# A three-stage layer on 8 cores: weight loads of the first projection in whole rows on two queues, and the causal linear attention with masked logarithms and one copy of the queries per head parity

## The chip, the cores and the metric

The kernel runs on 8 cores of one Trainium2 chip. Each core computes 4 of the 32 batches (4 x 32 rows, so 128 rows of 256 elements, one per partition), and the cores exchange nothing. The metric is the device time in microseconds of the slowest core. Engines are called PE (TensorE, the matmuls), ACT (ScalarE), DVE (VectorE), POOL (GpSimd) and SP (SyncE, which here only issues transfers).

## The reference, cut to what matters

```python
x = x + xattn(layernorm(x), ctx, ctx, Wq, bq, Wk, bk, Wv, bv, Wo, bo)   # 16 heads of 64, 257 keys
x = x + linear_attention(layernorm(x), Wq, Wk, Wv, Wo)                  # 16 heads of 16, causal
x = x + experts(layernorm(x), gate_w, w_gate, w_up, w_down, sw_gate, sw_up, sw_down)

# linear_attention, per head, q, k, v = rows of x @ W.T
qf, kf = softplus(q) + 1e-6, softplus(k) + 1e-6
for t: kv += outer(kf[t], v[t]); z += kf[t]
       out[t] = (qf[t] @ kv) / (qf[t] @ z + 1e-6)
```

The causal sum is computed as a masked product: scores kf.qf per head, times a triangle of ones, times the values with a column of ones added (that column gives the denominator). Softplus is computed as max(v, 0) + ln(1 + exp(-|v|)).

## The kernel before

All five engines have their program written out by hand, and semaphores order them; there is no scheduler. The order of the code is the order on each engine.

**Start.** SP loads x, then the query weights `wq` in two halves (one per half `kc` of the contraction, 512 KB each, so 4 KB of every 8 KB row), the key weights `wk` in two halves, then the contexts (`ct`, `cn`) and all later weights. ACT's queue loads the three small bias vectors into `bias_rows`. DVE normalizes x, PE transposes it (L935), then spreads the biases over the partitions (L944, 8 matmuls), then makes the queries (L955, 16 matmuls, `kc` outermost, so the first half of the weights is used before the second). `fold` (L972) multiplies the queries by the key weights and opens the cross-attention.

**Cross-attention.** Four batches in turn: scores (L986, L994), softmax on DVE and ACT, transposed probabilities (L1051), the product with the context (L921 to L923), then heads (L1038) and the output projection (L1089) into PSUM bank 4 (`O_BANK`).

**Linear attention.** `layernorm(1, ...)` reads the moments from PSUM, copies the rows to `x2` in SBUF (L703) and normalizes from that copy (`V.tensor_scalar(xn[:, w], rows[:, w], ...)`, L708). PE transposes (L935), makes queries and keys (L1102, `lin_made` 1 and 2) and values (L1106). Magnitude, exponential and logarithm run on ACT (L596, L601, L606), the rest of softplus on DVE (L812, L815, L819: `feat`). Since a head is 16 of the 128 partitions, DVE, ACT and POOL write 8 copies of each half of the query features, each masked to one head (`qx`, L806, L618, L497). Then 8 score matmuls over all 128 partitions (L1117), the causal mask on DVE (L829), numerators and denominators (L1127), division, output projection (L1140).

**Experts.** Ten chunks of 384 hidden columns (the last 64). Every chunk's weights are split in a high part (ACT, L507, `high`) and the rest (POOL, L478, `low`, three pieces per chunk), because PE multiplies them in a rounded type: gate and up (L1178, L1179, L1184), silu (L645), transposition (L1194), down (L921 to L923). The splits of chunks 0 to 2 run during cross-attention and the second layernorm, those of chunks 3, 4 and a third of 5 during the linear attention, the rest inside the expert loop, each started by ACT at a fixed point of PE's progress.

**Fillers.** PE's clock has two levels, and the code places `keep_warm(n, bank)` (L929: n matmuls 128x128 of the identity whose result nobody reads) where PE would otherwise wait:

```python
WARM = {"start": 9, "probs": 4, "norm": 10, "features": 7, "mask": 1, "halves": 1, "divide": 3, "copy": 2, "center": 4}
```

Of the kernel before, what the change touches and what calls it, by code (L numbers as in the profile page):

```python
# [23 lines left out]
F32R = mybir.dt.float32r  # L24
ALU = mybir.AluOpType
ACT = mybir.ActivationFunctionType
# [3 lines left out]
P = 128  # L30
D = 256
# [35 lines left out]
QX_COUNT = {"vector": (1, 2), "scalar": (1, 3), "pool": (1, 2)}  # L67
# [3 lines left out]
EPS = 1e-6  # L71
ROUTE_SCALE = 2.5
# [57 lines left out]
def build(nc, a, out):  # L130
    ctx = ExitStack()
    with ctx:
# [16 lines left out]
        of_head = sb("of_head", [P, LH // KC])  # L149
        zero = sb("zero", [P, 1])  # L150
# [56 lines left out]
        fm = sb("fm", [P, 2, KC, P])  # L207
        fa = sb("fa", [P, 3, 2 * KC * P])
        feat = sb("feat", [P, 2, KC, P])
        qx = [sb(f"qx{et}", [P, LH // KC, P]) for et in range(KC)]  # L210
# [47 lines left out]
        O_BANK, LIN_BANK, V_BANK = 4, (6, 3), 7  # L258
        SC_BANK, PV_BANK, Y_BANK = (0, 2), (1, 4), 3
# [7 lines left out]
        ld = {n: sem(f"{n}_loaded") for n in ("x", "bias", "wv", "wo", "lw")}  # L267
        wq_ld = [sem(f"query_weights_loaded{kc}") for kc in range(KC)]
        wk_ld = [sem(f"key_weights_loaded{g}") for g in range(2)]
# [50 lines left out]
        ln_f = sem("feature_log_ready")  # L320
        relu_done = sem("relu_done")
        v_ready = sem("values_ready")
        feat_ready = sem("features_ready")
        qx_ready = {e: sem(f"head_queries_ready_by_{e}") for e in QX_BY}
# [102 lines left out]
        def _(pool):  # L427
# [67 lines left out]
            pool.wait_ge(feat_ready, 1)  # L495
            for et, (lo, hi) in enumerate(QX_BY["pool"]):
                nc.gpsimd.tensor_tensor(qx[et][:, lo:hi], feat[:, 0, et, None, :].broadcast_to([P, hi - lo, P]),  # L497
                                        of_head[:, lo:hi, None].broadcast_to([P, hi - lo, P]), ALU.mult
                                        ).then_inc(qx_ready["pool"], 1)
# [781 lines left out]
```

## Time and profile before

| | |
|---|---|
| median of 3 runs | 124.39 us (122.82 to 131.31) |
| the profiled execution | 122.68 us |
| its span on the slowest core, core 6 | 120.8 us |
| spans of all cores | 117.4 to 120.8 us |
| PE busy on core 6 | 109.4 us, 91% |
| DVE, ACT, POOL busy | 50%, 51%, 67% |
| mean granted clock of PE, by core | 0.943 to 0.986 |

### The profile page before, as it was taken

How to read it: one execution, taken by the hardware profiler on the slowest of the kernel's cores; microseconds unless marked ns; L12 is line 12 of the kernel's file. 1: busy time of each engine (PE TensorE's matmuls, PEld its weight loads, DVE VectorE, ACT ScalarE, POOL GpSimd, SP SyncE). 2: the span in 40 equal slices, each digit the busy share in tenths (PEclk: the TensorE clock that was granted, in tenths of full speed). 3: DMA queues.
4: the chain of work that ended last, by engine and by line, in shares of the span. 5: the costliest groups of instructions: out<-in, count | busy, mean ns of one | idle time of the engine just before them, and what ended most of it. 6: DMA issues, size and time to landing. Idle time of an engine off the chain costs nothing.

```text
span 120.8 us, 2504 instructions; the slowest of 8 cores (117.4 to 120.8 us)
## 1 busy us (share of the span) xinstructions
PE 109.4 (91%) x974; PEld 100.3 (83%) x974; DVE 60.7 (50%) x170; ACT 61.5 (51%) x135; POOL 81.0 (67%) x72
## 2 busy tenths in 40 slices
PE   4939999997999999998994499898999999999991
PEld 4939998994989899896993398596999999999990
DVE  0520045879595968660229709656765322333331
ACT  2302006445386767656921047947357866665430
POOL 6700089999708979810999505899940999999900
PEclk9995589999999999999999557999999999999999
DMA  2899999999950001900898999400000391000001
GB/s 54 182 198 231 371 377 407 394 376 339 326 204 37 0 5 57 327 12 0 256 268 265 302 327 345 201 0 5 0 0 0 76 371 35 0 0 0 3 0 43
DMA packets 4811, 19.31 MB, mean 160 GB/s; under 512 B 704, under 2 KB 1600, under 8 KB 3264
## 3 DMA queue, kind: packets, MB, share of 16 engines
q1 hardware_dynamic: 4704, 19.15, 48.8%
q8 instruction: 7, 0.11, 0.4%
q14 instruction: 4, 0.03, 0.1%
q10 hardware_dynamic: 96, 0.01, 0.1%
HBM read 19.03 MB, written 0.13 MB: 159 GB/s over the span
## 4 chain that ended last, share of the span: by engine, by line
PE 78%; DVE 11%; DMA 5%; ACT 1%; issue 1%; ACTq 1%; DVEq 0%
PE ps L986 7%; PE ps L921 6%; PE ps L923 6%; PE ps L922 6%; PE ps L1178 6%; PE ps L1184 5%; PE ps L1179 5%; DMA bias_rows<-in_bv 5%; PE ps L955 5%; PE ps L972 4%; PE ps L1038 3%; PE ps L994 3%; PE ps L1051 3%; PE ps L1102 3%; PE ps L1089 3%; DVE xn L708 3%
## 5 line engine op out<-in xcount | busy, mean ns | idle before, releaser
L478 POOL TENSOR_TENSOR fw_l<-fw_raw,fw_h 128x768 fp32r<-128x768 f32 (+2 forms) x30 | 50.1, 1708 | 11.3 <-ACT fw_h L507 11.3
L507 ACT ACTIVATE fw_h<-fw_raw 128x768 fp32r<-128x768 f32 (+2 forms) x30 | 21.9, 789 | 0.0
L929 PE MATMUL ps<-ident 128*128 128x128 f32 x82 | 12.8, 311 | 1.6 <-POOL ident L430 1.6
L929 PEld LDWEIGHTS ps<-ident 128*128 128x128 f32 x82 | 12.1, 223 | 2.3 <-POOL ident L430 1.6
L895 DVE TENSOR_TENSOR hT_l<-ps,hT_h 128x384 fp32r<-128x384 f32 (+1 forms) x10 | 5.3, 530 | 17.0 <-ACT hT_h L507 17.0
L1178 PE MATMUL ps<-fw_h,x_h 128*128 128x384 f32 (+1 forms) x38 | 13.3, 351 | 0.2 <-ACT x_h L507 0.2
L1179 PE MATMUL ps<-fw_l,x_h 128*128 128x384 f32 (+1 forms) x38 | 12.6, 333 | 0.0
L448 POOL TENSOR_TENSOR ct_h<-ct,zero 128x516 fp32r<-128x516 f32 x4 | 4.2, 1048 | 9.8 <-DMA ct<-in_ctxT 9.8
L556 ACT ACTIVATE ps<-ps,mx 128x257 f32<-128x257 f32 x16 | 7.1, 444 | 5.1 <-DVE mx L760 5.1
L1184 PE MATMUL ps<-fw_h,x_l 128*128 128x384 f32 (+1 forms) x38 | 9.7, 336 | 0.0
L645 ACT ACTIVATE sg<-ps,lnt 128x384 f32<-128x384 f32 (+1 forms) x10 | 5.4, 555 | 7.8 <-PE ps L1184 7.6
L507 ACT ACTIVATE qu_h<-ps 128x512 fp32r<-128x512 f32 x8 | 4.2, 599 | 9.2 <-PE ps L972 9.2
L986 PE MATMUL ps<-ct_h,qu_h 128*128 128x258 f32 x32 | 8.7, 294 | 0.0
L986 PE MATMUL ps<-ct_l,qu_h 128*128 128x258 f32 x32 | 8.3, 282 | 0.0
L921 PE MATMUL ps<-fw_h,hT_h 128*128 128x256 f32 (+1 forms) x28 | 8.2, 293 | 0.0
L770 DVE TENSOR_SCALAR pr<-ps,rsum 128x256 f32<-128x256 f32 x16 | 7.7, 484 | 0.6
L922 PE MATMUL ps<-fw_l,hT_h 128*128 128x256 f32 (+1 forms) x28 | 7.9, 282 | 0.0
L923 PE MATMUL ps<-fw_h,hT_l 128*128 128x256 f32 (+1 forms) x28 | 7.9, 282 | 0.0
L775 DVE TENSOR_TENSOR pt_l<-ps,pt_h 128x512 fp32r<-128x512 f32 x8 | 5.4, 686 | 4.3 <-ACT pt_h L507 4.3
L1178 PEld LDWEIGHTS ps<-fw_h,x_h 128*128 128x128 f32 x38 | 7.2, 189 | 0.4 <-issue 0.4
L448 POOL TENSOR_TENSOR cn_h<-cn,zero 128x512 fp32r<-128x512 f32 x4 | 4.2, 1039 | 4.8 <-PE ps L923 4.7
L1179 PEld LDWEIGHTS ps<-fw_l,x_h 128*128 128x128 f32 x38 | 7.2, 189 | 0.0
(147 smaller groups left out, 260.3 us busy)
## 6 DMA issues: line engine op xcount, KB each, us to landing
fw_raw<-in_ffn SPq DMA_DIRECT2D x9, 1152.0 KB, 11.4
ct<-in_ctxT SPq DMA_DIRECT2D x4, 258.0 KB, 11.0
wq<-in_wqT SPq DMA_DIRECT2D x2, 512.0 KB, 6.8
wk<-in_wk SPq DMA_DIRECT2D x2, 512.0 KB, 11.7
cn<-in_ctx SPq DMA_DIRECT2D x4, 256.0 KB, 10.9
wv<-in_wvT SPq DMA_DIRECT2D x1, 1024.0 KB, 13.2
wo<-in_woT SPq DMA_DIRECT2D x1, 1024.0 KB, 16.8
lw<-in_lwT SPq DMA_DIRECT2D x1, 1024.0 KB, 18.8
```

The source lines that it names most:

```text
L448: nc.gpsimd.tensor_tensor(hi, raw, zero[:, 0:1, None].broadcast_to(list(raw.shape)), ALU.add).then_inc(done, 1)
L478: nc.gpsimd.tensor_tensor(fw_l[s][:, w], fw_raw[s][:, w], f32(fw_h[s][:, w]), ALU.subtract).then_inc(fw_low, 1)
L507: return nc.scalar.activation(dst, src, ACT.Identity)
L770: V.tensor_scalar(pr[b % 2][:, t, :], ps[:, t, 0:KT * P], rsum[:, b, t:t + 1], None, ALU.mult).then_inc(p_ready, 1)
L921: mm(dst, w[0], x[0], start=start, stop=False)
L922: mm(dst, w[0], x[1], start=False, stop=False)
L923: return mm(dst, w[1], x[0], start=False, stop=stop)
L929: mm(ps[:, bank, 0:P], ident[:], ident[:], start=True, stop=True)
L986: mm(ps[:, t, 0:NKP], qu_h[:, kc, b, t * P:(t + 1) * P], c[b % 2][:, kc, :], start=kc == 0 and c is ct_h, stop=False)
L1178: mm(dst, x3_h[:, kc, :], weights(fw_h, kc), start=kc == 0, stop=False)
L1179: mm(dst, x3_h[:, kc, :], weights(fw_l, kc), start=False, stop=False)
L1184: ins = mm(dst, x3_l[:, kc, :], weights(fw_h, kc), start=False, stop=kc == KC - 1)
```

## The change

Four things change. (1) The three bias vectors move from ACT's queue to SP's, ahead of `wk`; `wk` is one transfer of whole 8 KB rows, and `wq` is one transfer of whole rows on ACT's queue. PE runs 6 more fillers after the first transposition, waits for all of `wq`, makes the first half of the queries with `kc` innermost, spreads the biases, and makes the second half. (2) `layernorm(1)` normalizes straight from PSUM; the copy to `x2` comes later on DVE, and PE's fillers there become 2 long ones (512 columns, read from `lw`) and 4 short ones, in place of 10 short ones. (3) The features: the magnitude is a bitwise operation on DVE, `max(v, 0) + 1e-6` is written back into PSUM, and ACT takes the logarithm of `1 + parity * exp(-|v|)` twice for the queries. `parity` is 1 on the partitions of the even (or odd) heads, so one masked copy holds the 4 even heads of a half, and one the 4 odd ones: 2 copies in `qx`, both by DVE. A score matmul now covers one pair of heads (32 partitions) of one batch and one half, so there are 32 of them in place of 8, and they fill four PSUM banks. POOL and ACT no longer take part in `qx`. (4) PSUM banks are reassigned. No transfer of the expert weights changes its place or its wait.

```diff
-WARM = {"start": 9, "probs": 4, "norm": 10, "features": 7, "mask": 1, "halves": 1, "divide": 3, "copy": 2,
+WARM = {"start": 9, "weights": 6, "probs": 4, "norm": 4, "features": 4, "mask": 1, "halves": 1, "divide": 3, "copy": 2,
         "center": 4}
-QX_BY = {"vector": ((0, 4), (4, 8)), "scalar": ((7, 8), (2, 4)), "pool": ((4, 7), (0, 2))}
...
-        SC_BANK, PV_BANK, Y_BANK = (0, 2), (1, 4), 3
+        SC_BANK, PV_BANK, Y_BANK = (0, 1, 2, 3), (5, 4), 6
...
             sp.dma_start(x[:], a["x"]).then_inc(ld["x"], 16)
-            for kc in range(KC):
-                sp.dma_start(wq[:, kc], a["wqT"][:, kc]).then_inc(wq_ld[kc], 16)
-            for g in range(2):
-                w = slice(g * HP // 2, (g + 1) * HP // 2)
-                sp.dma_start(wk[:, w], a["wk"][:, w]).then_inc(wk_ld[g], 16)
+            for i, n in enumerate(("bq", "bk", "bv")):
+                sp.dma_start(bias_rows[:, i], a[n].rearrange("(g r) h -> g (r h)", r=BR)).then_inc(rows_ld, 16)
+            sp.dma_start(wk[:], a["wk"]).then_inc(ld["wk"], 16)
...
-            for i, n in enumerate(("bq", "bk", "bv")):
-                act.dma_start(bias_rows[:, i], a[n].rearrange("(g r) h -> g (r h)", r=BR)).then_inc(rows_ld, 16)
+            act.dma_start(wq[:], a["wqT"]).then_inc(ld["wq"], 16)
...
+            def query_log(odd):
+                act.wait_ge(fa_exp, 1)
+                nc.scalar.activation(fl[:, odd], fe[:, 0], ACT.Ln, bias=1.0, scale=parity[:, odd:odd + 1]
+                                     ).then_inc(ln_q, 1)
+
             feature_exp(0)
-            feature_log(0)
-            feature_abs(1)
+            query_log(0)
             feature_exp(1)
-            feature_log(1)
+            query_log(1)
+            act.wait_ge(fa_exp, 2)
+            nc.scalar.activation(fl[:, 2], fe[:, 1], ACT.Ln, bias=1.0).then_inc(ln_k, 1)
...
-            layernorm(1, ps[:, O_BANK, 0:D], x2[:])
+            layernorm(1, ps[:, O_BANK, 0:D])
             copy_rowsT(1)
...
+            def magnitude(j):
+                dve.wait_ge(lin_made, j + 1)
+                V.tensor_scalar(fa[:, j].bitcast(I32), made(j).bitcast(I32), SIGN_OFF, None, ALU.bitwise_and
+                                ).then_inc(fa_abs, 1)
+
+            def relu(j):
+
+                st.link(V.tensor_scalar(made(j), made(j), 0.0, EPS, ALU.max, ALU.add))
+
+            def head_queries(odd):
+                dve.wait_ge(ln_q, odd + 1)
+                V.scalar_tensor_tensor(qx[:, odd].rearrange("p k t -> p (k t)"), made(0), parity[:, odd:odd + 1],
+                                       fl[:, odd], ALU.mult, ALU.add).then_inc(qx_ready, 1)
+
+            magnitude(0)
+            magnitude(1)
+            relu(0)
+            head_queries(0)
+            relu(1)
             head_queries(1)
+            dve.wait_ge(ln_k, 1)
+            V.tensor_tensor(kf[:].rearrange("p k t -> p (k t)"), made(1), fl[:, 2], ALU.add).then_inc(kf_ready, 1)
+            V.tensor_copy(x2[:], ps[:, O_BANK, 0:D]).then_inc(rows_kept, 1)
...
+            def keep_warm_long(n, bank):
+
+                for _ in range(n):
+                    mm(ps[:, bank, :], ident[:], lw[:, 0].rearrange("p k d -> p (k d)"), start=True, stop=True)
...
+            keep_warm_long(1, 1)
             keep_warm(WARM["features"], 1)
-            pe.wait_ge(feat_ready, 2)
+            pe.wait_ge(qx_ready, 2)
+            pe.wait_ge(kf_ready, 1)
             for et in range(KC):
...
-                    ins = mm(ps[w, SC_BANK[et], 0:D], feat[:, 1, et, w], qx[et][:, :, w], start=True, stop=True)
-                ins.then_inc(sc_made, 1)
+                for g in range(P // T):
+                    pair = slice(T * g, T * g + T)
+                    for b in range(NB):
+                        w = slice(T * b, T * b + T)
+                        ins = mm(ps[w, SC_BANK[g], 2 * T * et:2 * T * (et + 1)], kf[pair, et, w], qx[pair, :, et, w],
+                                 start=True, stop=True)
+            ins.then_inc(sc_made, 1)
```

Where the work stands on the engines, at three places. First PE from its first instruction to the first `fold`; before:

```order
L929 MATMUL ps<-ident 128x128 [waits masks_steps]
L929 MATMUL ps<-ident 128x128 x8
L935 MATMUL ps<-ident,xn 128x128 [waits normalized_rows_ready] x2
L944 MATMUL ps<-bias_rows,spread 128x24 [waits masks_steps,bias_rows_loaded]
L944 MATMUL ps<-bias_rows,spread 128x24 x7
L955 MATMUL ps<-xT,wq 128x128 [waits query_weights_loaded0,rows_transposed_copied_by_vector,rows_transposed_copied_by_scalar]
L955 MATMUL ps<-xT,wq 128x128 x7
L955 MATMUL ps<-xT,wq 128x128 [waits query_weights_loaded1]
L955 MATMUL ps<-xT,wq 128x128 x7
L972 MATMUL ps<-q,wk 128x128 [waits queries_ready,key_weights_loaded0]
```

and in the changed kernel:

```order
L911 MATMUL ps<-ident 128x128 [waits masks_steps]
L911 MATMUL ps<-ident 128x128 x8
L922 MATMUL ps<-ident,xn 128x128 [waits normalized_rows_ready] x2
L911 MATMUL ps<-ident 128x128 x6
L944 MATMUL ps<-xT,wq 128x128 [waits wq_loaded,rows_transposed_copied_by_vector,rows_transposed_copied_by_scalar]
L944 MATMUL ps<-xT,wq 128x128 x7
L932 MATMUL ps<-bias_rows,spread 128x24 [waits masks_steps,bias_rows_loaded]
L932 MATMUL ps<-bias_rows,spread 128x24 x7
L944 MATMUL ps<-xT,wq 128x128 x8
L962 MATMUL ps<-q,wk 128x128 [waits queries_ready,wk_loaded]
```

Six fillers stand where the spreading of the biases stood, the first query matmul waits for the whole of `wq`, and the spreading is now in the middle of the queries.

Second DVE, from the roots of the second layernorm to the causal mask; before:

```order
L689 SCALAR_TENSOR_TENSOR lnt<-lnt 128x1 [waits dve_steps]
L708 TENSOR_SCALAR xn<-x_63,mv,lnt 128x128 [waits ln_root_ready]
L708 TENSOR_SCALAR xn<-x_63,mv,lnt 128x128
L714 COPY xT<-ps 128x128 [waits rows_transposed]
L812 TENSOR_SCALAR fm<-ps 128x256 [waits linear_features_made]
L815 TENSOR_SCALAR fm<-ps 128x256 [waits feature_magnitudes_ready]
L819 SCALAR_TENSOR_TENSOR feat<-fm,fa 128x256 [waits feature_log_ready,relu_done]
L806 TENSOR_TENSOR qx_108<-feat,of_head 128x512 [waits features_ready]
L819 SCALAR_TENSOR_TENSOR feat<-fm,fa 128x256 [waits feature_log_ready]
L806 TENSOR_TENSOR qx_109<-feat,of_head 128x512
L829 TENSOR_TENSOR am<-ps,causal 128x256 [waits linear_scores_made,masks_steps]
```

and in the changed kernel:

```order
L668 SCALAR_TENSOR_TENSOR lnt<-lnt 128x1 [waits dve_steps]
L683 TENSOR_SCALAR xn<-ps,mv,lnt 128x128 [waits ln_root_ready]
L683 TENSOR_SCALAR xn<-ps,mv,lnt 128x128
L689 COPY xT<-ps 128x128 [waits rows_transposed]
L784 TENSOR_SCALAR fa<-ps 128x256 [waits linear_features_made] x2
L789 TENSOR_SCALAR ps<-ps 128x256
L793 SCALAR_TENSOR_TENSOR qx<-ps,parity,fl 128x256 [waits query_feature_logs_ready,dve_steps]
L789 TENSOR_SCALAR ps<-ps 128x256
L793 SCALAR_TENSOR_TENSOR qx<-ps,parity,fl 128x256 [waits query_feature_logs_ready,dve_steps]
L803 TENSOR_TENSOR kf<-ps,fl 128x256 [waits key_feature_log_ready]
L804 COPY x_64<-ps 128x256
L808 TENSOR_TENSOR am<-ps,causal 128x256 [waits linear_scores_made,masks_steps]
```

The two normalizing instructions read PSUM in place of the SBUF copy, and of the feature instructions none has both of its large inputs in SBUF.

Third PE, from the second layernorm to the first numerators, in the changed kernel (before, 10 fillers L929 stood ahead of the transpositions, 7 ahead of the scores, and the scores were 4 and 4 matmuls 32x256):

```order
L916 MATMUL ps<-lw,ident 128x512 [waits lw_loaded]
L916 MATMUL ps<-lw,ident 128x512
L911 MATMUL ps<-ident 128x128 x4
L922 MATMUL ps<-ident,xn 128x128 [waits normalized_rows_ready] x2
L1093 MATMUL ps<-xT,lw 128x128 [waits rows_transposed_copied_by_scalar]
L1093 MATMUL ps<-xT,lw 128x128 [waits rows_transposed_copied_by_vector]
L1093 MATMUL ps<-xT,lw 128x128 x6
L1097 MATMUL ps<-lw,xT 128x256 x2
L916 MATMUL ps<-lw,ident 128x512
L911 MATMUL ps<-ident 128x128 x4
L1109 MATMUL ps<-qx,kf 32x64 [waits key_features_ready,head_queries_ready]
L1109 MATMUL ps<-qx,kf 32x64 x31
```

All 32 score matmuls now stand behind one wait, for both query copies and the key features, and the causal mask waits for the last of them.

## Rows read from the trace of the kernel before

**Rows 1.** Spans and mean granted clock by core, two cores

```profile
core 5: 117.4 us, clock 0.985
core 6: 120.8 us, clock 0.943
```

**Rows 2.** Chain of waits of core 6, in time: start us, us, what

```profile
1.71 6.21 DMA bias_rows<-in_bv
7.96 2.76 PE ps L944 x16
10.72 6.19 PE ps L955 x32
16.96 2.06 PE ps L972 x32
...
68.82 3.75 PE ps L1102 x16
```

**Rows 3.** Windows of core 6: us; busy of PE, PEld, DVE, ACT, POOL; PEclk, DMA share, GB/s

```profile
8.00:9.00 1.00, 1.00 (x9) 1.00 (x10) 0.00 (x0) 0.00 (x0) 0.00 (x0) 0.96 0.85 131
11.00:12.00 1.00, 1.00 (x6) 1.00 (x6) 0.00 (x0) 0.41 (x2) 0.00 (x0) 0.50 1.05 326
...
67.00:68.00 1.00, 0.00 (x0) 0.00 (x0) 1.00 (x1) 0.23 (x1) 1.00 (x1) 0.50 1.08 313
```

**Rows 4.** Tile wq: its issues, and time from issue to landing of the halves

```profile
L377 SPq DMA_DIRECT2D wq<-in_wqT x2: 421/422/424, 1.2 to 1.7; - x2
...
DMA to landing us min/median/max: 5.5/6.8/8.1
```

**Rows 5.** Tile wk: time from issue to landing of the two halves

```profile
DMA to landing us min/median/max: 11.3/11.7/12.1
```

**Rows 6.** Timeline of core 6, the start: start us, us, engine, line, operation

```profile
1.58 4.13 PE L929 MATMUL ps<-ident 128*128 128x128 f32 x18 [1.58 <-POOL ident L430]
2.17 1.58 SPq L380 DMA_DIRECT2D wk<-in_wk  x2
3.32 0.43 DVE L678 BATCH_NORM_STATS2 stats<-x 128x6 f32<-128x256 f32 x1 [3.32 <-DMA x<-in_x]
```

**Rows 7.** Timeline of core 6, the second layernorm, with POOL beside it

```profile
57.55 10.66 POOL L478 TENSOR_TENSOR fw_l<-fw_raw,fw_h 128x768 fp32r<-128x768 f32 x6 [5.79 <-ACT fw_h L507]
62.41 2.39 PE L929 MATMUL ps<-ident 128*128 128x128 f32 x20
64.74 3.55 DVE L708 TENSOR_SCALAR xn<-x,mv,lnt 128x128 f32<-128x128 f32 x2
```

**Rows 8.** Timeline of core 6, the third layernorm: PSUM input while POOL works

```profile
83.11 0.61 DVE L846 TENSOR_SCALAR xn<-ps,mv 128x128 f32<-128x128 f32 x2
```

**Rows 9.** Timeline of core 5, queries and keys of the linear attention

```profile
66.15 1.83 PE L1102 MATMUL ps<-xT,lw 128*128 128x128 f32 x14 [0.15 <-DVE xT L714]
67.81 1.03 PE L1106 MATMUL ps<-lw,xT 128*128 128x256 f32 x4
```

**Rows 10.** Timeline of core 6, features to numerators

```profile
71.31 0.42 ACT L601 ACTIVATE fa<-fa 128x256 f32<-128x256 f32 x1
...
72.60 0.42 DVE L812 TENSOR_SCALAR fm<-ps 128x256 f32<-128x256 f32 x1 [3.45 <-PE ps L1102]
...
75.43 1.10 DVE L806 TENSOR_TENSOR qx<-feat,of_head 128x512 f32<-128x512 f32 x1
...
76.58 0.64 PE L1117 MATMUL ps<-qx,feat 128*32 128x256 f32 x8 [0.36 <-DVE qx L806]
...
77.57 0.73 PE L1127 MATMUL ps<-vaug,am 32*32 32x18 f32 x64
```

**Rows 11.** Timeline of core 5, the expert loop's opening

```profile
80.77 1.77 DVE L689 SCALAR_TENSOR_TENSOR lnt<-lnt 128x1 f32<-128x1 f32 x1
...
85.67 0.44 PE L1178 MATMUL ps<-fw_h,x_h 128*128 128x384 f32 x1 [0.48 <-ACT sg L645]
```

**Rows 12.** Timeline of core 6, POOL in the expert loop

```profile
93.48 21.42 POOL L478 TENSOR_TENSOR fw_l<-fw_raw,fw_h 128x768 fp32r<-128x768 f32 x14 [4.58 <-ACT fw_h L507]
```

More of the change, by code:

```diff
@@ L71 @@
 EPS = 1e-6
+SIGN_OFF = 0x7FFFFFFF
 ROUTE_SCALE = 2.5
@@ L206, in build @@
         place["at"] = PROBS
[L207 to L210, printed above, removed]
+        fa = sb("fa", [P, 2, KC * P])
+        fe = sb("fe", [P, 2, KC * P])
+        fl = sb("fl", [P, 3, KC * P])
+        kf = sb("kf", [P, KC, P])
+        qx = sb("qx", [P, 2, KC, P])
         am = sb("am", [P, KC, LH // KC, T])
@@ L264, in f32 @@
             return ap.bitcast(F32)
-        ld = {n: sem(f"{n}_loaded") for n in ("x", "bias", "wv", "wo", "lw")}
-        wq_ld = [sem(f"query_weights_loaded{kc}") for kc in range(KC)]
-        wk_ld = [sem(f"key_weights_loaded{g}") for g in range(2)]
+        ld = {n: sem(f"{n}_loaded") for n in ("x", "bias", "wq", "wk", "wv", "wo", "lw")}
         rows_ld = sem("bias_rows_loaded")
@@ L493, in _ @@
                 low(c)
[L495 to L499, printed above, removed]
             for c in range(3, CHUNKS):
@@ L697, in halves, with layernorm @@
                 return [slice(kc * P, (kc + 1) * P) for kc in range(KC)]
-            def layernorm(n, rows, keep=None):
+            def layernorm(n, rows):
                 moments(n, rows)
                 half_variance(n)
-                if keep is not None:
-                    V.tensor_copy(keep, rows).then_inc(rows_kept, 1)
-                    dve.wait_ge(rows_kept, n)
-                    rows = keep
                 inverse_root(n)
@@ L726, in _ @@
             dve.wait_ge(masks, IDENT)
-            st.add(V.tensor_reduce(of_head[:], ident[:].rearrange("p (h c) -> p h c", c=LD), AX.X, ALU.add))
+            st.link(V.tensor_reduce(of_head[:], ident[:].rearrange("p (h c) -> p h c", c=LD), AX.X, ALU.add))
+            st.add(V.tensor_reduce(parity[:], of_head[:].rearrange("p (g c) -> p c g", c=2), AX.X, ALU.add))
             V.memset(bkd[:], 0.0).then_inc(bkd_ready, 1)
@@ L811, in _, with made @@
-            dve.wait_ge(lin_made, 2)
-            V.tensor_scalar(fm[:, 1], bank3(LIN_BANK[1], 4)[:, 0:KC], 0.0, None, ALU.max).then_inc(relu_done, 1)
-            dve.wait_ge(fa_abs, 1)
-            V.tensor_scalar(fm[:, 0], bank3(LIN_BANK[0], 4)[:, 0:KC], 0.0, None, ALU.max).then_inc(relu_done, 1)
-            dve.wait_ge(relu_done, 2)
-            for j in range(2):
-                dve.wait_ge(ln_f, j + 1)
-                V.scalar_tensor_tensor(feat[:, j].rearrange("p k t -> p (k t)"),
-                                       fm[:, j].rearrange("p k t -> p (k t)"), EPS, fa[:, 2, j * D:(j + 1) * D],
-                                       ALU.add, ALU.add).then_inc(feat_ready, 1)
-                if j == 0:
-                    dve.wait_ge(feat_ready, 1)
-                    head_queries(0)
+            def made(j):
+                return ps[:, LIN_BANK[j], 0:D]
```

94 lines of the change are left out of this document (39 added, 55 removed).

## The prediction

> **What bounds the kernel now.** I first read the spans by core [rows 1]: the slowest, core 6, has the lowest mean clock of PE, 0.943, and core 5 with 0.985 is 3.4 us shorter. So where the clock falls matters to the metric. Then the chain of waits in time [rows 2]. From 1.71 to 7.9 us it waits for the last of three 4 KB bias loads. Then PE alone holds it through the start (L944, L955, fold at 16.96), and PE holds the cross-attention too. The next piece that is not PE at work is the second layernorm. From 68.82 on it is queries and keys, features, scores, and then the expert loop, again PE. The reader should see that POOL, although 67% busy, is no link of the chain.
>
> The windows say which of this PE work ran at 1.2 GHz [rows 3]: the stretch at 11 us, while the queries were made, and the one at 67 us, after PE had idled through most of the layernorm. The 32 passes of L955 took 6.19 us, 0.19 each [rows 2]; at 2.4 GHz a pass of the same width takes 2.39/20 = 0.12 us [rows 7].
>
> The layernorm itself is the odd place [rows 7]. Its two normalizing instructions took 3.55 us. The same pair with its input in PSUM took 0.61 us, with POOL busy beside it too [rows 8]. In the slow pair the input is the SBUF copy `x2`, and POOL's six splits of 1.78 us each run back to back from 57.55 to 68.21; the pair ends at 68.29, right behind one of POOL's ends (57.55 + 6 x 1.78 = 68.2), its first half right behind the one before. So DVE waits for POOL there, 1.5 us per half.
>
> **The change part by part. 1. The layernorm.** The input becomes PSUM: 3.55 becomes 0.61, which is 2.94 off the chain; the copy to `x2` (0.42 us) lay beside ACT's work and moves to DVE's time during the scores, so it costs nothing there while the scores take over 0.45 us. New cover on PE: 4 short fillers are 8 passes of 0.12, 0.96 us; 2 long ones have the columns of 8 short ones, 1.92 us. Together 2.88 us, from 62.41 to 65.29 [rows 7], while the first half of the rows is ready at 64.74 + 0.31 = 65.05. So the fillers now end last and give 0.2 back. **Gain 2.75 us.** Bounds: 2.94 if long fillers are cheaper by column, 2.0 if DVE's pair still meets POOL once for half a split.
>
> **2. The clock of queries and keys.** PE no longer has the hole between 64.8 and 68.3, in which it was idle but for one transposition. I expect it to stay at 2.4 GHz. Core 5, whose clock did not fall, took 1.83 us for 14 of the passes [rows 9], 2.09 for 16; core 6 took 3.75 [rows 2]. **Gain 1.66 us**, from zero (the clock falls all the same) to 1.7.
>
> **3. Features.** Before, from the keys made (68.82 + 3.75 = 72.57) to the first numerators (77.57) [rows 2, 10]: 5.00 us. Now DVE runs, after the keys are made, magnitude(1), relu(0), head queries(0), relu(1), head queries(1), key features: six instructions of 256 columns. The nearest row, also reading PSUM, is 0.42 us [rows 10], with 0.04 between them 2.76 us. ACT meanwhile has exponential, log, exponential, log, log at 0.42 [rows 10]; its first pair is done before DVE needs it, the last log at about 1.8, the key features start at 2.3, so ACT is not late. None of these DVE instructions has both large inputs in SBUF, so I give them no wait for POOL. PE in the same 2.76 us has the values (1.03 [rows 9]), one long filler (0.96) and 4 short ones (0.96): 2.95. PE is 0.15 late; the fillers decide the start, at 2.95. Then 32 score matmuls, 64 passes. No row has this shape. The nearest from below is the numerators: 64 passes of 18 columns in 0.73 us [rows 10]. From above: 64 columns are half a short filler's 128, so 0.06 us a pass and 3.8 us if nothing overlaps. The old scores, 8 passes of 256 columns in 0.64 us [rows 10], are 0.08 a pass, where 256 columns alone would need 0.24: three at a time. By that ratio 3.8 us become 1.3, and the numerators' floor is 0.73; I take 1.0, nearer the numerators, whose matmuls are as small. Then the first half of the mask, 0.41 + 0.05. Sum 2.95 + 1.0 + 0.46 = 4.4 against 5.0. **Gain 0.6 us** (2.2 us lost at the upper bound, 0.9 gained at the lower).
>
> Here the Trainium skill speaks against the change. The rows say only that passes on different column groups of PE ran about three at a time. The skill's page "TensorE: Matmul & The Clock Gate", section "The mechanism" of its part on packing small matmuls, says that a weight load goes under a running matmul only if it sits on another group of rows; in the new loop four matmuls in turn share their row group. By the rule the scores would go towards their upper bound, by the rows towards 1 us.
>
> What the score wait holds back: the mask of the first half used to overlap the second half's scores; that loss is in the sum. POOL is freed of 2 copies (it waited for them with all its later splits queued behind), and ACT drops two magnitudes and three masked copies and gains one logarithm ahead of its next splits; so the splits of chunks 3 to 5 start no later than before relative to PE.
>
> **4. The start.** It is the open part. Removed from the chain: the wait for the last bias load, 7.9 us [rows 2]. Added: one wait for all of `wq`. Before, the halves were issued at 1.2 and 1.7 us and landed 5.5 and 8.1 us later [rows 4], so at 6.7 and 9.8, ahead of `wk` in one queue. Now `wk` (issued about 2.5: 1.2 and three bias loads of 0.42, by the issue time in [rows 4]) flows beside it. From below: x, `wq` and `wk` are 2.23 MB; at the 326 GB/s of [rows 3] they need 6.8 us and are all in at about 9.5, `wq` possibly at 7. From above: at the old rate both land together where `wk` landed, at about 2.6 + 12.1 = 14.7, its two issues beginning at 2.17 and taking 1.58 [rows 5, 6]. Whether whole rows lift the rate above the 131 GB/s seen while half rows were read [rows 3] no row decides. I take 9.5 for `wq`, near the old landing of its second half. x (DVE starts at 3.32 [rows 6]) may come a microsecond later beside `wq`; the fillers and the wait for `wq` hide that.
>
> From there PE has 32 passes and the spreading. At 2.4 GHz: 3.84 plus half of 2.76, 5.2 us, fold at 14.7. At 1.2 GHz: as before, 6.19 + 2.76 = 9.0, fold at 18.5. The 9 start fillers took 4.13 us, 0.23 a pass [rows 6], so PE is slow there; six more fillers fill 1.4 us of the hole up to 9.5 and leave about 2, as long a hole as the one ahead of L944 (5.7 to 7.96 with two transpositions in it [rows 2, 6]), behind which the clock fell. So I expect part of this stretch at the low clock: fold at 16.2 against 16.96. **Gain 0.7 us** (2.3 gained to 1.5 lost with `wq` at 9.5). `wk` is used only at the fold, and neither `ct` nor POOL's splits of it are in the chain before, so I cost them at nothing; if `wk` lands after the fold could start, the fold waits, which is rival (a). Nothing in the cross-attention changes; it moves as a block.
>
> **5. Experts.** Same work. The last 14 splits on POOL run from 93.48 to 114.90 without a gap [rows 12], and their start is released by ACT behind PE's second chunk (the code's `HIGH_AFTER`), so they move along with PE. One thing can be lost: core 5 had a step on a single column in the third layernorm take 1.77 us and PE idle 0.48 for it [rows 11]; a new phase between POOL and DVE can cost core 6 that 0.5 as well.
>
> **Sum.** 2.75 + 1.66 + 0.6 + 0.7 = 5.7 us off core 6's profiled execution of 122.68 (span 120.8): 117.0. Core 5 would get 3.4 plus its share of the start, and end near 114 in span, so core 6's kind of core stays the slowest. The median shown, 124.39, is of three runs that spread widely; I forecast against the profiled 122.68, as the lowest run, 122.82, lies beside it. I predict 117.0 us.
>
> **The rivals.**
> (a) `wq` waits for `wk`. The two streams share the rate, and the slow rate was not due to half rows. At 12.5 us for `wq` and 8 us of half-slow work the fold starts at 20.5, 3.5 later than before: 117.0 + 0.7 + 3.5 = 121.2. With `wq` at 14.7 and 9.0 us it starts at 23.7: 124.4, slower than before. This decides against the change from a fold at 22.0, so from `wq` landing at about 13. For it: the DMA share was 0.85 at 131 GB/s [rows 3], so the engines were not idle. Against: the first half was in at 6.7. The skill's page "DMA: Bandwidth & Descriptors", section "Issuing engines are not separate DMA queues", says that transfers from two engines interleave on the same DMA engines and only issue time is saved; by that the second queue makes `wq` later, as this rival has it. Chance 0.12, of which a third is the far end, where a low clock reaching into the fold would add what is missing to 2% above before.
> (b) The clock falls in the linear attention all the same. Queries and keys cost 1.66 more, the values 1.0 (twice 1.03), the fillers behind them 1.9: 117.0 + 4.6 = 121.6 at worst, 119.3 if it falls half way. Against: PE has no hole over 0.4 us there. Chance 0.08.
> (c) The score matmuls do not overlap: 3.8 instead of 1.0 us, 119.8. Chance 0.10.
> (d) `wq` comes at 7 to 8 and the clock holds: fold at 12.5 to 14, 114 to 115.5. The holes on PE would be under 1 us. Chance 0.15.
> The forecast, 115.5 to 118.5, has 0.55.
>
> **How the numbers follow.** The range leaves out the far end of (a) and half of (b) and (d): 114.3 to 120.6. A measurement of this kernel can tell about 2%, here 2.5 us. Faster by more (under 120.2): the forecast, (c), (d) and half of (b), 0.84. Within 2%: most of (a), half of (b), 0.12. Slower: 0.04.
>
> **What would show it.** The pair of normalizing instructions at about 0.6 us with POOL busy; PEclk 1.00 from the output projection to the experts; queries and keys in about 2.1 us; 4.4 us from keys to numerators, with the score group at 1.0 (0.7 to 1.3); `wq` landing near 9.5 and fold near 16. The prediction is wrong if the landing of `wq` passes 12, if DVE's new instructions still stretch beside POOL, or if the expert loop is longer than before.

## The result, and the profile after

The changed kernel took 124.52 us (median of 20 runs, 123.43 to 135.04), the kernel before 124.77 (20 runs). The ratio of after to before is 1.0104, with a 95% interval of 1.0062 to 1.0147: one per cent slower, inside the 2% that count as no change. The medians are over all executions, while every ratio here leaves out those in which the cores of one die show a lower clock or which took over 1.5% longer than the fastest of their kernel, and so the two point different ways. I had forecast 117.0 with a range of 114.3 to 120.6. The profiled execution took 125.42 us. Its cores spread over 3.0 us, about as far as those of before (3.4, [rows 1]), but from 120.7 up, where the slowest before took 120.8; core 2 is the slowest, core 4 the fastest.

```profile
core 2: 123.7 us, clock 0.971
core 4: 120.7 us, clock 0.970
```

The start, core 2 (timeline: start us, us, engine, line, operation, and in brackets the idle time before it and what ended it; then the landing time of `wq`):

```profile
0.80 0.40 ACTq L516 DMA_DIRECT2D wq<-in_wqT  x1
0.81 0.38 SPq L375 DMA_DIRECT2D x<-in_x  x1
...
3.49 0.42 SPq L378 DMA_DIRECT2D wk<-in_wk  x1
...
7.67 0.43 DVE L657 BATCH_NORM_STATS2 stats<-x 128x6 f32<-128x256 f32 x1 [7.67 <-DMA x<-in_x]
```
```profile
DMA to landing us min/median/max: 8.5/8.5/8.5
```

`wq` landed at 0.80 + 8.5 = 9.3 us, where I had put it (9.5); on the other cores it was in at 7.3 to 9.0. But x, 128 KB, came at 7.67 instead of 3.32 [rows 6], and at 5.9 to 7.8 on the other cores. The chain of waits shows what stood behind it:

```profile
0.81 6.84 DMA x<-in_x
9.88 0.73 PE ps L922 x2
10.61 2.56 PE ps L911 x12
13.17 2.26 PE ps L944 x16
15.43 1.89 PE ps L932 x16
17.32 1.98 PE ps L944 x16
19.30 1.99 PE ps L962 x32
```

The first link is now x. The six new fillers, meant for the wait for `wq`, run from 10.6 to 13.2, when `wq` has long been in. Behind them PE works at the high clock: the queries take 2.26 + 1.98 us for 32 passes, where L955 took 6.19 [rows 2]. The fold starts at 19.3 against 16.96.

The second layernorm to the experts, core 2, DVE and then PE:

```profile
64.90 0.43 DVE L657 BATCH_NORM_STATS2 stats<-ps 128x6 f32<-128x256 f32 x1 [3.22 <-PE ps L1079]
...
67.02 0.73 DVE L683 TENSOR_SCALAR xn<-ps,mv,lnt 128x128 f32<-128x128 f32 x2
```
```profile
68.18 2.16 PE L1093 MATMUL ps<-xT,lw 128*128 128x128 f32 x16
...
73.00 0.84 PE L1109 MATMUL ps<-qx,kf 32*32 32x64 f32 x64
73.78 0.49 PE L911 MATMUL ps<-ident 128*128 128x128 f32 x2
74.52 0.72 PE L1120 MATMUL ps<-vaug,am 32*32 32x18 f32 x64 [0.26 <-DVE am L808]
75.17 0.70 PE L1127 MATMUL ps<-x,ident 128*128 128x256 f32 x2
75.71 0.38 PE L911 MATMUL ps<-ident 128*128 128x128 f32 x2
76.02 0.37 PE L1120 MATMUL ps<-vaug,am 32*32 32x18 f32 x23
79.80 0.77 PE L1120 MATMUL ps<-vaug,am 32*32 32x18 f32 x41 [3.40 <-issue]
...
83.22 1.91 PE L1134 MATMUL ps<-lw,oT 128*128 128x256 f32 x4
...
87.05 0.41 PE L1172 MATMUL ps<-fw_h,x_h 128*128 128x384 f32 x1 [0.20 <-ACT x_h L500]
```

Up to 76.4 this is the forecast: the layernorm pair at 0.73 us [rows 7: 3.55], queries and keys in 2.16 [rows 2: 3.75], the score group in 0.84. Then PE stands still for 3.40 us between the 23rd and the 24th matmul of one loop. The stall has no releaser ("issue": the engine waited for nothing that the profile shows). It is on all eight cores, 2.8 to 3.6 us long, at the same place, behind the first 1446 instructions of PE (weight loads and matmuls, counted in order of time). In the kernel before nothing of the kind stood in the numerators [rows 10]; the longest such wait, behind 1444 instructions, was 0.3 us. Behind the stall the clock is low, here 0.63 and on the other cores 0.66 to 0.81, in the windows (as in [rows 3], with PEclk ahead of the DMA share):

```profile
67.00:76.00 9.00, 8.64 (x171) 6.86 (x169) 5.56 (x16) 6.19 (x12) 6.46 (x4) 1.00 0.99 300
76.00:79.00 3.00, 0.39 (x24) 0.27 (x23) 0.03 (x1) 0.00 (x0) 3.00 (x3) 0.98 0.95 389
79.00:88.00 9.00, 8.01 (x74) 7.24 (x74) 3.89 (x26) 2.77 (x7) 6.49 (x4) 0.63 0.05 20
```

From 67 to 79 us the DMA engines are all but full: first with the rest of chunks 4 and 5 (landed at 70.4 and 74.1), then with chunks 6 and 7, whose loads are issued once the output projection is made (64.9) and whose last packet ends at 81.0. The DMA queues name one more user. Of the window 73 to 77.2 us, and then of 77.2 to 79 (queue, kind: packets, MB, share of the engines):

```profile
q1 hardware_dynamic: 173, 1.39, 98.2%
```
```profile
q1 hardware_dynamic: 80, 0.72, 95.9%
q8 instruction: 1, 0.02, 3.2%
```

The record of one 16 KB packet of kind "instruction" begins at 77.5, and PE goes on 2.3 us later (2.3 to 2.5 on all eight cores). The record does not name the engine that the packet is for; that it is PE's I infer from this timing. As a mark of PE's progress I take its 1152nd instruction, behind which such a packet follows in every kernel here. On core 2 it follows after 4.4 us (3.8 to 4.7 on the eight cores); in the kernel before, on core 6, after 1.4 us (1.4 to 1.9), at 78.0, when the chunk loads had just drained (77.6).

So core 2 carries, beside core 6 of before, three losses: 2.3 us at the start, the stall, and the low clock behind it. From the end of the stall (79.80) to the experts (87.05) it took 7.25 us; a core at the high clock, shown below under "Loads held", takes 4.93 for the same stretch (77.18 to 82.11), 2.3 less. Its span is 2.9 us longer than core 6's; the sum is drawn up further below. It compares two single executions, and these lie further apart than the kernels do: this one is 0.9 us above its kernel's median, the one before 2.1 below.

### The profile page after: what moved, and what is told of

It is laid out like the page before. It is cut to its first block, busy times and chain, and to the rows that moved or that the text cites. A ratio compares the mean times of both kernels' runs of the same rounds, so it can differ in the third digit from the quotient of the medians.

```text
span 123.7 us, 2592 instructions; the slowest of 8 cores (120.7 to 123.7 us)
## 1 busy us (share of the span) xinstructions
PE 110.2 (89%) x1022; PEld 100.3 (81%) x1022; DVE 57.2 (46%) x172; ACT 60.1 (49%) x131; POOL 78.7 (64%) x70
## 4 chain that ended last, share of the span: by engine, by line
PE 83%; DMA 6%; DVE 4%; issue 4%; ACT 1%; DVEq 0%; ACTq 0%
PE ps L911 7%; PE ps L976 6%; PE ps L903 6%; PE ps L905 6%; PE ps L904 6%; DMA x<-in_x 6%; PE ps L1172 5%; PE ps L1178 5%; PE ps L1173 5%; PE ps L944 3%; PE ps L1028 3%; PE ps L962 3%; PE ps L984 3%; PE ps L1041 3%; PE ps L1079 3%
## 5 line engine op out<-in xcount | busy, mean ns | idle before, releaser
L476 POOL TENSOR_TENSOR fw_l<-fw_raw,fw_h 128x768 fp32r<-128x768 f32 (+2 forms) x30 | 50.0, 1700 | 19.7 <-ACT fw_h L500 19.7
L911 PEld LDWEIGHTS ps<-ident 128*128 128x128 f32 x76 | 14.3, 274 | 2.9 <-POOL ident L428 1.6
L911 PE MATMUL ps<-ident 128*128 128x128 f32 x76 | 15.2, 364 | 1.6 <-POOL ident L428 1.6
L877 DVE TENSOR_TENSOR hT_l<-ps,hT_h 128x384 fp32r<-128x384 f32 (+1 forms) x10 | 5.3, 531 | 17.1 <-ACT hT_h L500 17.0
L1173 PE MATMUL ps<-fw_l,x_h 128*128 128x384 f32 (+1 forms) x38 | 12.6, 334 | 0.0
L446 POOL TENSOR_TENSOR ct_h<-ct,zero 128x516 fp32r<-128x516 f32 x4 | 4.2, 1044 | 11.5 <-DMA ct<-in_ctxT 7.6
L1178 PEld LDWEIGHTS ps<-fw_h,x_l 128*128 128x128 f32 x38 | 6.8, 188 | 0.0
```

The source lines that it names most:

```text
L446: nc.gpsimd.tensor_tensor(hi, raw, zero[:, 0:1, None].broadcast_to(list(raw.shape)), ALU.add).then_inc(done, 1)
L476: nc.gpsimd.tensor_tensor(fw_l[s][:, w], fw_raw[s][:, w], f32(fw_h[s][:, w]), ALU.subtract).then_inc(fw_low, 1)
L911: mm(ps[:, bank, 0:P], ident[:], ident[:], start=True, stop=True)
L1173: mm(dst, x3_h[:, kc, :], weights(fw_l, kc), start=False, stop=False)
L1178: ins = mm(dst, x3_l[:, kc, :], weights(fw_h, kc), start=False, stop=kc == KC - 1)
```

## The experiments

Two theories were tested. **F**: PE's instructions come in blocks by DMA; the block that PE needs in the numerators stands behind the rows of chunk 6 and 7, and PE runs dry. **S**: x stands behind `wq`'s large rows, issued at the same moment on another queue. Ratios are against the kernel before in the same job, with 95% intervals.

**Only the start.** The kernel before, with these lines of the changed one, the six fillers and the new order of spreading and queries:

```diff
-            for kc in range(KC):
-                sp.dma_start(wq[:, kc], ...)        # then wk in two halves
+            for i, n in enumerate(("bq", "bk", "bv")):
+                sp.dma_start(bias_rows[:, i], ...)
+            sp.dma_start(wk[:], a["wk"])
...
+            act.dma_start(wq[:], a["wqT"])          # the biases' place before
```

> The kernel before with only the start of the changed one: wq in whole rows from ScalarE's queue, the bias rows and wk in whole rows from SyncE's, six fillers ahead of the queries, the spreading of the biases between their halves. Layernorm, features and scores are the old ones. Theory S (x's small rows stand behind wq's large ones in the DMA engines, then the fillers stand ahead of the queries at the low clock): the first statistics start near 7 us instead of 3.3, the fold near 19 instead of 17.0, and the kernel is 2.0 to 2.5 us slower than the one before. Rival: the start costs nothing by itself, since the chip moves the whole program and the difference belongs to the chip at hand; then within 0.7 us. Theory F (instruction fetch): no idle PE of over 1 us in the numerators, as in the kernel before, since PE's burst of short matmuls there is the old one.

Measured: 127.54 us, ratio 1.0284 [1.0136, 1.0432]. Statistics at 4.4 to 7.3 us, fold at 14.2 to 19.6 by core. The x that comes late is there with the start alone. The time is 3.5 us up by the ratio, more than S said, but not all of it is the start's: the stall was not quite absent, 0.6 to 1.2 us on seven cores and 2.0 on one, so F's line for this kernel was too low.

**Only the attention.** The changed kernel with the start of before (the diff above, backwards).

> The changed kernel with the start of the one before (x, wq in two halves and wk in two halves from SyncE's queue, biases from ScalarE's, spreading ahead of the queries, no fillers ahead of them). Theory S: statistics at 3.3 us, fold at 17.0, everything up to the output projection as before. The layernorm pair at 0.7 us, queries and keys in 2.1 to 2.2, numerators begun 4.2 us after the keys. Theory F: PE still idles 2.8 to 3.6 us in the middle of the numerators, at the same instruction of PE, or six instructions later in its order (the fillers are gone). Sum by both: 5.2 gained, 3.4 and about 1.4 of a lower clock behind it lost, so 0.4 to 1.5 us faster than before. Rival to F (the stall hangs on when the program reaches that place in the stream of the start's transfers, so a start that is 2.3 us earlier misses it): no stall, 4 to 5 us faster than before.

Measured: 124.71 us, ratio 1.0102 [1.0002, 1.0203]. The stall is there on every core, 2.6 to 3.6 us. Core 1:

```profile
75.94 0.48 PE L1122 MATMUL ps<-vaug,am 32*32 32x18 f32 x35
80.00 0.62 PE L1122 MATMUL ps<-vaug,am 32*32 32x18 f32 x29 [3.58 <-issue]
```

The break sits behind 35 matmuls of the loop instead of 23. The six fillers that are gone were 24 of PE's instructions, 12 matmul passes with their weight loads: the stall keeps its count in PE's stream, 1446, and moves 12 matmuls further into the loop. A wait for a buffer or a semaphore would have stayed at its matmul. The time was a miss: I expected a gain of 0.4 to 1.5 us. The old start let me down, with the fold at 14.0 to 19.2 us. On the four cores where it came last (17.4 to 19.2) the biases' landing ended an idle time of 1.9 to 3.0 us, and the queries behind it took 6.4 to 6.5 us, about as in [rows 2]. On the two cores with the shortest such idle time, 0.5 and 1.0 us, they took 5.5 and 5.4. Core 1 again:

```profile
9.17 3.60 PE L936 MATMUL ps<-bias_rows,spread 16*128 16x24 f32 x16 [2.62 <-DMA bias_rows<-in_bv]
12.70 6.38 PE L947 MATMUL ps<-xT,wq 128*128 128x128 f32 x32
19.13 1.13 PE L964 MATMUL ps<-q,wk 64*128 64x128 f32 x15
```

**x first.** One line in the changed kernel, ahead of ScalarE's issue of `wq`:

```diff
+            act.wait_ge(ld["x"], 16)
             act.dma_start(wq[:], a["wqT"]).then_inc(ld["wq"], 16)
```

> The changed kernel with one wait more: ScalarE issues wq only once x has landed. Theory S: statistics back at 3.0 to 3.7 us. wq is issued at about 3 instead of 0.8 and lands at 10 to 11.5; the fillers are done by then (start fillers 5.8, transposes about 6.5, six fillers about 8), so the queries start at 10 to 11.5 and the fold comes at 16.5 to 18.0: 1.3 to 2.7 us faster than the changed kernel. Rival (x is late through the shared rate of all transfers, not through wq's place ahead of it): statistics still after 5 us. Rival (the fold is set by wk, landing near 12.4, and by the low clock, not by x): fold still at 18.5 or later. The stall in the numerators stays at 2.8 to 3.6 us.

Measured: 131.71 us, ratio 1.0662 [1.0488, 1.0836]. x was back at 2.8 to 3.0 us, as S says; the rest was wrong. `wq`, issued at 2.9 and now sharing the engines with `wk` and the contexts, took 10.7 us. PE stood idle for 5.74 us, and the clock was at its lower level behind that (core 2; columns as above):

```profile
8.00:13.00 5.00, 0.01 (x1) 0.00 (x0) 0.00 (x0) 0.00 (x0) 0.00 (x0) 0.98 0.96 268
13.00:21.00 8.00, 7.25 (x33) 7.00 (x33) 0.00 (x0) 0.00 (x0) 4.60 (x4) 0.50 0.85 148
```

The fold came at 24.7. So in the changed kernel the late x had one good side: the fillers came to stand right ahead of the queries, and there the queries ran at the high clock.

**Loads held.** The changed kernel, with the loads of chunks 6 and 7 issued later; on core 2 of the changed kernel ACT first splits chunk 6 at 98.2 us.

```diff
                 elif c == 6:
-                    sp.wait_ge(o_made, 1)
+                    sp.wait_ge(y_made, 1)
```

> The changed kernel with the loads of the chunks 6 and 7 held back until the linear attention's output is made, behind the numerators, instead of the cross-attention's output. They are needed after 100 us. Theory F (PE's instruction fetch waits behind chunk rows in the DMA engines while PE runs through its short matmuls): the fetch comes about 1 us after PE's 1152nd instruction instead of 4 us, the idle time of 3.4 us in the numerators shrinks to 0 to 0.8, the clock behind it stays up, and the kernel is 3.5 to 5 us faster than the changed one. Rival (PE runs through 256 short matmul instructions faster than any fetch can follow): the idle time stays over 2.5 us and the time within 1 us of the changed kernel's. Rival (the stall is a wait on PSUM or on a semaphore that the profile doesn't show): as the second.

Measured: 120.65 us, ratio 0.9741 [0.9623, 0.9859], 3.9 us under the changed kernel. The stall is at most 0.6 us, the clock 1.000 on seven cores of eight. Core 4, the slowest, PE, and its DMA queues from 73 to 75 us:

```profile
76.47 0.37 PE L1120 MATMUL ps<-vaug,am 32*32 32x18 f32 x23
77.18 0.53 PE L1120 MATMUL ps<-vaug,am 32*32 32x18 f32 x41 [0.33 <-issue]
...
79.16 1.03 PE L1134 MATMUL ps<-lw,oT 128*128 128x256 f32 x4
...
82.11 0.41 PE L1172 MATMUL ps<-fw_h,x_h 128*128 128x384 f32 x1 [0.20 <-ACT x_h L500]
```
```profile
q8 instruction: 1, 0.02, 3.9%
```

The instruction packet, alone on the engines, is at 74.5, 1.0 us after PE's 1152nd instruction (0.9 to 1.6 on the eight cores), and PE stops at 76.8, to go on at 77.18. From the second layernorm's statistics (65.34) to the experts this core takes 16.8 us; core 6 of before took 84.31 - 62.61 = 21.7. The difference, 4.9 us, lies near the sum of my parts 1 to 3, 5.0. The held loads landed at 86.7 and 89.5, and chunk 6 is first used at 93.6.

**The same hold in the kernel before** (the diff above, nothing else).

> The kernel before with nothing changed but the loads of chunks 6 and 7, held until the linear attention's output is made. Theory F: the kernel before hardly waited for a fetch there (idle PE of 0.3 us in the numerators), so holding the loads is worth 0 to 0.5 us: ratio 0.995 to 1.0. Rival (the loads slow the linear attention in other ways as well, by SBUF traffic or power, and holding them would have helped any kernel as much): ratio 0.98 or less.

Measured: ratio 1.0025 [0.9893, 1.0158]. Holding the loads by itself is worth nothing that this interval can tell. The 3.9 us are there in the changed kernel only.

**One load held** (chunk 7 alone waits for `y_made`).

> The changed kernel with only chunk 7's load held until the linear attention's output is made; chunk 6's is issued at the cross-attention's output as before. 1.15 MB of 2.3 are left in the way. Theory F: chunk 6 drains about 3.5 us earlier than chunk 7 did (73.5 to 77 us instead of 77 to 81), so the fetch is late on those cores alone where it drains after PE's 1152nd instruction (72 to 74 us): idle time in the numerators between 0.3 and 2.5 us, differing by core, and 1 to 4 us gained on the changed kernel. Rival (what matters is that the queue is free at all): either 3.4 us as in the changed kernel or the 0.2 to 0.8 us of both loads held.

Measured: ratio 0.9878 [0.9634, 1.0121], with the profiled execution at 121.59. The interval decides nothing; the trace does: idle times of 0.4 to 1.8 us by core, between the at most 0.6 of both held and the 2.8 to 3.6 of none.

**F turned round.** The kernel before, with its loads of chunk 6 and 7 issued later, so that they cross the fetch:

```diff
                 elif c == 6:
-                    sp.wait_ge(o_made, 1)
+                    sp.wait_ge(lin_made, 2)
```

> The kernel before, with the loads of the chunks 6 and 7 issued later: at the keys made (68.8 + 3.8 = 72.6 us) instead of at the cross-attention's output. Nothing else is changed, and its scores and their PE instructions are the old ones. Theory F turned round: the load now runs from 74 to 81 us across the fetch, which in the kernel before came 1.4 us after PE's 1152nd instruction with the engines free; it comes 3 to 5 us after it, and PE idles 1 to 3.5 us in or near the numerators, where it idled 0.3: 1 to 3.5 us slower than before, ratio 1.01 to 1.03. Rival (the stall belongs to the new scores' many short matmuls, and the loads only add to it): idle time under 0.8 us, ratio 0.995 to 1.005.

Measured: ratio 1.0349 [1.0241, 1.0458]. All eight cores have the stall, 1.3 to 3.6 us, behind 1444 instructions, and the packet now begins 3.0 to 5.5 us after the 1152nd. Core 3:

```profile
80.11 0.73 PE L1127 MATMUL ps<-vaug,am 32*32 32x18 f32 x64
80.78 0.94 PE L929 MATMUL ps<-ident 128*128 128x128 f32 x6
85.31 0.44 PE L935 MATMUL ps<-ident,o 128*128 128x128 f32 x2 [3.60 <-issue]
```

The old scores with their few instructions stall as well, once the loads are in the way. The rival that blames the new scores is out. F is shown from both sides: taking the loads out of the packet's way all but removes the stall, and putting them there makes one.

**The old start with the loads held.** The changed attention, the start of before, the hold.

> The changed linear attention with the start of the kernel before and the two chunk loads held. In the kernel with both loads held and the new start, the fold came at 16.7 to 19.7 us on the eight cores; in the one with the old start alone and the changed attention at 14.0 to 19.2. Theory S (x behind wq's rows costs the start 2.3 us): slowest core's fold at 17 to 19, so 0.5 to 2.5 us faster than with the new start: 118 to 120 us. Rival (the old start falls to the low clock in the queries as often as x is late in the new one): within 0.5 us of it.

Measured: 120.41 us, ratio 0.9762 [0.9664, 0.9860], the same as with the new start (0.9741). The rival won. Most cores fold early here (13.9 to 15.4 on five of them, where the new start has 16.7 to 19.7), but the metric is the slowest core, and there the queries fell to the low clock: fold at 19.1 against 19.7. The two starts have different faults, and within these intervals they cost the slowest core the same. With early loads it is the same picture (1.0102 with the old start, 1.0104 with the new). Only "Only the start" has the new one dearer, so what it costs the metric stays open between nothing and about 3 us.

**One queue.** SyncE issues x, `wq`, `wk`, in whole rows; ScalarE the biases; fillers, order of the queries and the hold as they are.

```diff
-            for i, n in enumerate(("bq", "bk", "bv")):
-                sp.dma_start(bias_rows[:, i], ...)
+            sp.dma_start(wq[:], a["wqT"]).then_inc(ld["wq"], 16)
             sp.dma_start(wk[:], a["wk"]).then_inc(ld["wk"], 16)
...
-            act.dma_start(wq[:], a["wqT"]).then_inc(ld["wq"], 16)
+            for i, n in enumerate(("bq", "bk", "bv")):
+                act.dma_start(bias_rows[:, i], ...)
```

> The changed kernel with the two chunk loads held and the start's transfers in one queue: SyncE issues x, then wq in whole rows, then wk in whole rows; ScalarE issues the three bias loads as before. Fillers and the order of the queries are those of the changed kernel. Theory S (order in the DMA engines decides): statistics at 3.0 to 3.7 us; wq, with nothing but x ahead of it and wk behind, lands at 7 to 9; six fillers end near 8; the queries start at 8 to 9.5 after a hole under 1.5 us, at the high clock; fold at 13 to 15.5 on all cores instead of 16.7 to 19.7, and 2.5 to 4 us faster than with the two queues: 116.5 to 118 us. Rival (whole rows alone are slow, or wk beside wq is not the matter): wq lands at 10 or later and the fold stays over 17.

> The fastest version so far once more, for its interval: changed linear attention, loads of chunks 6 and 7 held, and x, wq and wk in whole rows from one queue. Seen before: 116.45 to 117.63 us in its undisturbed runs, fold at 13.8 to 15.8. Expected the same, 116 to 118 us, ratio 0.93 to 0.96. Rival (that reading was luck of the chip at hand): ratio over 0.97.

Measured: ratio 0.9476 [0.9302, 0.9650], and the second time, with more runs, 0.9404 [0.9291, 0.9517]; these five executions took 116.45 to 117.91 us. The other ten of the fifteen took 126 to 127 us. The start of core 6, the slowest, in the second profile:

```profile
3.87 0.43 DVE L657 BATCH_NORM_STATS2 stats<-x 128x6 f32<-128x256 f32 x1 [3.87 <-DMA x<-in_x]
...
6.61 1.59 PE L911 MATMUL ps<-ident 128*128 128x128 f32 x12
...
9.87 2.02 PE L944 MATMUL ps<-xT,wq 128*128 128x128 f32 x16 [1.68 <-DMA wq<-in_wqT]
11.83 1.96 PE L932 MATMUL ps<-bias_rows,spread 16*128 16x24 f32 x16
```

`wq` landed at 9.7, no sooner than from its own queue (9.3) or as the second half before (9.8). What is gained is x at 3.9 (3.1 to 4.0 on the eight cores), the fillers where PE waits for `wq`, and the high clock behind them: fold at 13.7 to 15.8 on all cores.

**One queue, loads early.** The same start, without the hold.

> The changed kernel with x, wq and wk in whole rows from one queue, chunk loads as early as in the changed kernel. Theory F and theory S together: fold at 13.8 to 15.8 as in the version with both edits, statistics at 3 to 4; but PE idle for 2.8 to 3.6 us in the numerators and a low clock for some us behind it, so 3.5 to 5 us slower than with the loads held: 120 to 122 us, 1 to 3.5 us faster than before. Rival (with the start 4 us earlier, the loads, which hang on PE's progress, are no longer in the way of the fetch): stall under 1.5 us, 117 to 118.5 us.

Measured: 122.24 us, ratio 0.9719 [0.9617, 0.9820]. The stall is 3.2 to 4.3 us on all cores, although the fold came 2 to 6 us earlier than in the changed kernel: the loads hang on PE's progress and move along. Within the intervals, of about one per cent each, the two faults add up. By the ratios, one queue is worth 3.9% with early loads (1.0104 to 0.9719) and 3.0% with held ones (0.9741 to 0.944, the mean of the two readings); the hold is worth 3.6% with two queues and 2.8% with one.

**`wk` on the second queue.** As the one-queue version, but ScalarE issues `wk` first and then the biases.

> As the fastest version, but wk in whole rows goes from ScalarE's queue, issued there first, ahead of the three bias loads, while SyncE issues x and then wq. It asks whether any large transfer on a second queue, issued at the moment of x, pushes x back. Theory S: x's small rows again stand behind large rows issued at the same moment: statistics at 5.5 to 8 us, wq, sharing the DMA engines with wk, lands at 11 to 13, fold at 17 to 20, and 3 to 4.5 us slower than with one queue. Rival (x was late only through wq's issue on a queue that was served first, or through the three bias loads between x and wk): statistics at 3 to 4, and the fold with them at 14 to 16.

Measured: 120.67 us in the profiled execution, and 120.67 to 131.14 over all six; there is no interval. Statistics at 5.2 to 7.3 us, queries from 11.3 to 12.6, fold at 17.1 to 19.5, as S says. x, first in its own queue, was late beside either matrix, 1 MB in 8 KB rows, that another queue issued at the same moment. How the engines divide their time between two queues no run here shows.

## Why the prediction was wrong

- **Part 1, layernorm: right.** 0.73 us for the pair (forecast 0.61), POOL busy beside it. The fillers end at 67.5, beside the pair.
- **Part 2, clock: right up to the numerators.** PEclk is 1.00 from 67 to 76 us, queries and keys take 2.16 us (forecast 2.09). "PEclk 1.00 from the output projection to the experts" failed behind the stall, at 0.63.
- **Part 3, features: right in its own terms.** 4.2 us from the keys made (68.18 + 2.16 = 70.34) to the numerators (74.52), forecast 4.4; the score group 0.84, forecast 1.0. Rival (c) is out: 64 passes of 64 columns took 13 ns each, so the rule on row groups that the prediction cites, from the Trainium skill's page "TensorE: Matmul & The Clock Gate", section "The mechanism", does not set their price here. From the statistics to the first numerators parts 1 to 3 gained 5.3 us (77.57 - 62.61 = 14.96 before, 74.52 - 64.90 = 9.62 after); 4.9 are left of it at the experts where the loads are held and the stall is 0.33.
- **Part 4, start: the step that failed first** is "x may come a microsecond later beside `wq`; the fillers and the wait for `wq` hide that". x came 4.3 us later. Behind it stand 2.2 us of layernorm, two transpositions and six fillers, 5.5 us in all, so x sets the queries' start at 13.2, 3.9 after `wq`. There was little to hide it in: with x at 3.32 the same 5.5 us end at 8.8, half a microsecond ahead of `wq`. I had given the six fillers 1.4 us, the price of the high clock, beside my own 0.23 us a pass for this stretch, by which 12 passes are 2.8; they took 2.56. The high clock of the queries gave back part of the loss. Size: 0.7 us of gain forecast, 2.3 of loss between these two profiles. I had taken core 6's fold at 16.96 as the old start's value, when it ranges up to 19.2 in the runs with that start. The Trainium skill's page "DMA: Bandwidth & Descriptors", section "Issuing engines are not separate DMA queues", says that transfers of different issuers interleave on the same engines. The trace agrees (x at 7.67 instead of 3.32); I applied it to `wq` against `wk`, and not to the small transfer that everything waits for.
- **The missing term: the stall.** No part and no rival held it. I costed the gain of parts 1 to 3 as if PE's instructions were always there, and what lies between the first numerators and the experts had no term at all. The change let PE reach its 1446th instruction sooner after the output projection, on which the loads hang: on core 2 some 11.5 us after it, with the loads running to 81.0; on core 6 of before 18 us after it, with the loads in by 77.6. The time saved was spent waiting for the transfer that had been hidden in it. Of the mechanism the Trainium skill's page "Runtime: NRT & Kernel Launch", section "Instruction fetch mechanics", says that instructions come in 16 KiB blocks of 256 by DMA while the block before is executed, at a cost that is mostly hidden. The trace agrees on the size of the packet; "mostly hidden" holds for the kernel before and not for the changed one (3.40 us).
- **The sum.** I forecast 5.7 us off. Measured, core 2 against core 6 of before: 4.9 gained by parts 1 to 3 (the value where the stall is 0.33), then lost 2.3 at the start, 3.1 for the stall (3.40 instead of 0.33) and 2.3 for the clock behind it: 2.8 lost, where the spans differ by 2.9. Against the forecast that is 3.0 us at the start, 3.1 for the stall and 2.3 for the clock, 8.4 in all, as 125.42 is above 117.0. No case of mine held two of these losses together, so the result lies outside the range. Its lower end was off as well: rival (d), a fold at 12.5 to 14, gives 113.3 to 114.8 by my own sum, not 114 to 115.5. With both faults removed, one queue and the loads held, the kernel took 116.45 to 117.91 us, about what was forecast for the change; but that is another start than the one I costed, and its fold comes 0.5 to 2.5 us before my 16.2.

## What to carry to other kernels

When a change makes a dense run of short PE instructions faster, ask where its next instruction blocks come from: an idle time with the releaser "issue", at the same instruction count on every core, beside full DMA engines, points to such a transfer, and holding back bulk loads that are needed late took it from 2.8 to 3.6 us down to at most 0.6 here. Look where the first small input of a program lands when a second queue starts a large transfer at the same moment: here it came 2.2 to 4.8 us later, and the cure was one queue with the small input first. Read the start from the slowest core of several profiles, and with it how long PE idles there and which clock follows: with the old start and the new attention four cores idled 1.9 to 3.0 us for the biases, and their fold came 3 to 5 us after the earliest core's.

## What the runs showed that I had not expected

- With no load in the way (core 4 with the loads held) the instruction packet begins 1.0 us after PE's 1152nd instruction, and PE goes on 2.6 us after that (2.2 to 2.9 on the seven cores that stop). PE had work for 3.3 us from that instruction on, so the packet was only just hidden even then.
- The stall costs twice: on core 2 its 3.4 us, and 2.3 more with a PEclk of 0.63 in the 9 us behind it. On the other cores the clock fell less, and the medians of the changed kernel with early and with held loads lie 3.9 us apart.
- `wq` took about as long from issue to landing from either queue: 6.5 to 8.5 us, by core, from its own, and 6.3 to 8.6 from the shared one (with the loads held).
